# A second strip of the matrix turned on the chip, the units that need no load spread anew, and fewer whole units

### What is the reference?

```python
h = relu(layernorm(x))
coefs = exp(-evals * clip(t[0], 1e-8))[:, None]
x = x + adj @ (coefs * (adj.T @ h))              # "spectrum", then "diffuse"
h = relu(layernorm(x))
w = where(adj < 1, exp(-(1/adj - 1)**2 / (2 * 0.5**2)), 0)
out = x + w @ (h @ W + B)                        # "message"
```

### What does the change do?

Chunk 1's rows are tiles 4 to 7. Of the strip that segment 0 reads, their units are now turned by TensorE as well, just ahead of units 4 to 7 ("far"), copied by ScalarE two to four units later into slots 8 to 11 of `own`, and used as four diffuse units of chunk 1 that aren't loaded. They stand in segment 1. The eight own units left ahead of the end of the spectrum stand at other places (two, four and two in segments 1 to 3), and four own units lie among the loaded units of chunk 1. In segment 0, tiles 10, 12, ... 30 are split and no longer whole.

```diff
--- before.py
+++ after.py
@@ -50,6 +50,26 @@
 SPECTRUM, DIFFUSE, MESSAGE = "spectrum", "diffuse", "message"
+FAR_CHUNK = 1
+FAR_TILES = range(BLOCK * FAR_CHUNK, BLOCK * (FAR_CHUNK + 1))
+FAR_STRIPS = (0,)
+FAR_PLACES = {0: (4, 5, 6, 7)}
+FAR_EARLY = {0: [(1, at) for at in (14, 17, 21, 24)]}
+FAR_MEMORY = {0: 8}
+FAR_BANKS = (0, 6, 2, 0)
+FAR_LAGS = {0: (2, 3, 3, 4)}
+def strip_groups(q):
+    return range(GROUPS // STRIPS * q, GROUPS // STRIPS * (q + 1))
+FAR_GROUPS = [g for q in FAR_STRIPS for g in strip_groups(q)]
 def stream():
@@ -59,10 +79,18 @@
             units += [(SPECTRUM, f, i, q) for q in range(bank // PIECES, (bank + count) // PIECES)]
             if (f, at) in OWN_EARLY:
                 units.append((DIFFUSE, 0, OWN_EARLY.index((f, at))))
-    early = len(OWN_EARLY)
-    units += [(DIFFUSE, 1, g) for g in range(early)]
-    units += [(DIFFUSE, 0, g) for g in range(early, GROUPS)]
-    units += [(DIFFUSE, 1, g) for g in range(early, GROUPS)]
+            for q in FAR_STRIPS:
+                if (f, at) in FAR_EARLY[q]:
+                    units.append((DIFFUSE, FAR_CHUNK, strip_groups(q)[FAR_EARLY[q].index((f, at))]))
+    known = GROUPS - GROUPS // STRIPS
+    later = iter(range(len(OWN_EARLY), known))
+    for g in BETWEEN:
+        units.append((DIFFUSE, 1, g))
+        if g in OWN_AMONG:
+            units.append((DIFFUSE, 0, next(later)))
+    units += [(DIFFUSE, 0, g) for g in range(known, GROUPS)]
+    units += [(DIFFUSE, 1, g) for g in range(known, GROUPS)]
     for m in range(2, CHUNKS):
         for g in range(GROUPS):
             units.append((DIFFUSE, m, g))
@@ -74,34 +102,43 @@
 def tile_order(f):
-    order = list(range(TILES))
-    if f > 0:
-        order = order[BLOCK:]
-        for i in range(BLOCK):
-            order.insert(OWN_FROM + OWN_SPACE * i, i)
-    return order
+    placed = {OWN_FROM + OWN_SPACE * i: i for i in range(BLOCK)} if f > 0 else {}
+    if f in FAR_STRIPS:
+        placed |= dict(zip(FAR_PLACES[f], FAR_TILES))
+    others = iter(i for i in range(TILES) if i not in placed.values())
+    return [placed[at] if at in placed else next(others) for at in range(TILES)]
 OWN_FROM, OWN_SPACE = 10, 5
 TILE_ORDER = [tile_order(f) for f in range(len(SEGMENTS))]
-OWN_EARLY = [(f, at) for f in (1, 2, 3) for at in (14, 18, 22, 26)]
+OWN_EARLY = [*((1, at) for at in (19, 28)), *((2, at) for at in (4, 10, 18, 26)), *((3, at) for at in (10, 22))]
+BETWEEN, OWN_AMONG = (4, 5, 7, 8, 9, 6, 10, 11), (5, 8, 9, 10)
 MESSAGES_IN = {3: 0, 4: 1, 5: 2, 6: 3}
 UNITS = stream()
 AT = {unit: u for u, unit in enumerate(UNITS)}
 SEG_END = [AT[SPECTRUM, f, TILE_ORDER[f][-1], (bank + count) // PIECES - 1] for f, (bank, count) in enumerate(SEGMENTS)]
 H_END = SEG_END[-1]
+CHUNK_START = [min(AT[DIFFUSE, m, g] for g in range(GROUPS)) for m in range(CHUNKS)]
 CHUNK_END = [AT[DIFFUSE, m, GROUPS - 1] for m in range(CHUNKS)]
 OWN_AT = [AT[DIFFUSE, 0, g] for g in range(GROUPS)]
 LAST = CHUNKS - 1
 TURNED_STRIPS = STRIPS - 1
+TURNED_GROUPS = TURNED_STRIPS * GROUPS // STRIPS
+LAST_STRIP = GROUPS - GROUPS // STRIPS
 OWN_LOADS = {118: 12, 128: 13, 138: 14, 146: 15}
 KEPT = [u for u, unit in enumerate(UNITS) if unit[0] == SPECTRUM and unit[2] < BLOCK and unit[3] < TURNED_STRIPS]
 KEPT_BY_DVE = (1,)
+FAR = [AT[SPECTRUM, q, i, q] for q in FAR_STRIPS for i in FAR_TILES]
+FAR_COPY = [AT[SPECTRUM, q, i, q] + lag for q in FAR_STRIPS for i, lag in zip(FAR_TILES, FAR_LAGS[q])]
+FAR_LAST = {FAR_MEMORY[q]: AT[DIFFUSE, FAR_CHUNK, strip_groups(q)[-1]] for q in FAR_STRIPS}
 KEEP_BANKS = ((2, 0, 6), (2,), (2,), (2,))
 END = len(UNITS)
@@ -112,7 +149,7 @@
-WHOLE_TILES = ((*range(10), *range(10, 32, 2)), (), (), ())
+WHOLE_TILES = ((*range(10),), (), (), ())
 WHOLE_GROUPS = (6,)
@@ -143,7 +180,11 @@
 LO_SWITCH = H_END + 3
-LOADED = [u for u, unit in enumerate(UNITS) if unit[0] != MESSAGE and not is_own(u)]
+def is_far(u):
+    return UNITS[u][0] == DIFFUSE and UNITS[u][1] == FAR_CHUNK and UNITS[u][2] in FAR_GROUPS
+LOADED = [u for u, unit in enumerate(UNITS) if unit[0] != MESSAGE and not is_own(u) and not is_far(u)]
 NTH_LOADED = {u: n for n, u in enumerate(LOADED)}
 MORE_RAW = 2
@@ -271,7 +312,7 @@
     nc = bass.Bass("TRN2", target_bir_lowering=False, dynamic_dma_scratch_size=256)
     adj_nat = nc.dram_tensor("adj_nat", [STRIPS, TILES, P, UNIT], F32, kind="ExternalInput").ap()
     adj_t = nc.dram_tensor("adj_t", [LAST, GROUPS, P, UNIT], F32, kind="ExternalInput").ap()
-    own_t = nc.dram_tensor("own_t", [GROUPS // STRIPS, P, UNIT], F32, kind="ExternalInput").ap()
+    own_t = nc.dram_tensor("own_t", [GROUPS - TURNED_GROUPS, P, UNIT], F32, kind="ExternalInput").ap()
     x_in = nc.dram_tensor("x_in", [CHUNKS // 2, P, 2 * BLOCK, C], F32, kind="ExternalInput").ap()
     evals = nc.dram_tensor("evals", [P, TILES], F32, kind="ExternalInput").ap()
     t_in = nc.dram_tensor("t_in", [P, 1], F32, kind="ExternalInput").ap()
@@ -339,6 +380,8 @@
     raw_here = [sem(f"raw_here{i}") for i in range(RAW + MORE_RAW)]
     own_here = sem("own_here")
     own_turned = sem("own_turned")
+    far_turned = sem("far_turned")
+    far_kept = sem("far_kept")
     dve_kept = sem("dve_kept")
     act_kept = sem("act_kept")
     hi_done = sem("hi_done")
@@ -457,14 +500,17 @@
         if UNITS[u][0] == MESSAGE:
             return own[:, PARTS * UNITS[u][1] + UNITS[u][2], :]
+        if is_far(u):
+            strip, at = divmod(UNITS[u][2], GROUPS // STRIPS)
+            return own[:, FAR_MEMORY[strip] + at, :]
         return own[:, UNITS[u][2], :] if is_own(u) else raw_of(u)
     def wait_own(eng, g):
         strip = g * STRIPS // GROUPS
-        if strip == TURNED_STRIPS:
-            eng.wait_ge(own_here, 16 * (g - TURNED_STRIPS * GROUPS // STRIPS + 1))
+        if strip >= TURNED_STRIPS:
+            eng.wait_ge(own_here, 16 * (g - TURNED_GROUPS + 1))
             return
         last = max(n for n, u in enumerate(KEPT) if UNITS[u][3] == strip)
         by_dve = sum(n <= last for n in KEPT_BY_DVE)
@@ -487,6 +533,19 @@
         return rows_of[:, :, i * P:(i + 1) * P], \
             ps[:, keep_bank(n):keep_bank(n) + PIECES, :].rearrange("p b (t n) -> p (b t) n", n=P)
+    def far_place(n):
+        strip, i = FAR_STRIPS[n // BLOCK], n % BLOCK
+        rows_of = own[:, FAR_MEMORY[strip]:FAR_MEMORY[strip] + GROUPS // STRIPS, :]
+        return rows_of.rearrange("p g (t n) -> p (g t) n", t=PIECES)[:, :, i * P:(i + 1) * P], \
+            ps[:, FAR_BANKS[n]:FAR_BANKS[n] + PIECES, :].rearrange("p b (t n) -> p (b t) n", n=P)
+    def wait_far_bank(eng, bank, n):
+        before = [k for k in range(n) if FAR_BANKS[k] == bank]
+        if before:
+            eng.wait_ge(far_kept, before[-1] + 1)
     def wait_source(eng, u):
         if UNITS[u][0] == MESSAGE:
@@ -494,6 +553,9 @@
         elif is_own(u):
             wait_own(eng, UNITS[u][2])
+        elif is_far(u):
+            eng.wait_ge(far_kept, BLOCK * (FAR_STRIPS.index(UNITS[u][2] * STRIPS // GROUPS) + 1))
         else:
             eng.wait_ge(raw_here[RAW_SLOT[NTH_LOADED[u]]], 16 * RAW_USE[NTH_LOADED[u]])
@@ -555,11 +617,11 @@
                                  x_in[c // 2, :, at:at + count * BLOCK, :]).then_inc(x_here[c], 16)
                 if u in OWN_LOADS:
                     g = OWN_LOADS[u]
-                    if g == min(OWN_LOADS.values()):
+                    if g == LAST_STRIP:
                         sp.wait_ge(unit_used, SEG_END[0] + 1)
                         sp.wait_ge(h_ready, CHUNKS)
-                    sp.dma_start(own[:, g, :], own_t[g - TURNED_STRIPS * GROUPS // STRIPS]).then_inc(own_here, 16)
+                    sp.dma_start(own[:, g, :], own_t[g - TURNED_GROUPS]).then_inc(own_here, 16)
                 if u == EVALS_AT:
                     for dst, src in ((ev_sb, evals), (t_sb, t_in)):
                         sp.dma_start(dst[:, :], src).then_inc(evals_here, 16)
@@ -569,7 +631,7 @@
                 kind = UNITS[u][0]
                 if kind == MESSAGE:
                     continue
-                if is_own(u):
+                if is_own(u) or is_far(u):
                     continue
                 n = NTH_LOADED[u]
                 before = RAW_BEFORE[n]
@@ -581,6 +643,9 @@
                     if before in KEPT:
                         sp.wait_ge(own_turned, KEPT.index(before) + 1)
+                    if before in FAR:
+                        sp.wait_ge(far_turned, FAR.index(before) + 1)
                 if kind == SPECTRUM:
                     src = adj_nat[UNITS[u][3], UNITS[u][2]]
                 else:
@@ -643,9 +708,17 @@
                     act.wait_ge(centred, c + 1)
                     nc.scalar.activation(block_of(node_hi, c), block_of(h, c), ACT.Copy).then_inc(h_hi_ready, 1)
+                for n in range(len(FAR)):
+                    if FAR_COPY[n] == u:
+                        act.wait_ge(far_turned, n + 1)
+                        nc.scalar.activation(*far_place(n), ACT.Copy).then_inc(far_kept, 1)
```

(22 more changed lines are left out.)

### Where does the old version spend its time?

The page is one execution under the profiler, slowest core; times in us unless marked ns, Lnnn a source line. Parts: engine busy times, 40 slices in busy tenths (PEclk is TensorE's granted clock), DMA queues, the critical chain, the costliest instruction groups (busy, mean ns, idle before and its releaser), DMA issues.

```text
span 432.3 us, 7411 instructions; the slowest of 8 cores (429.3 to 432.5 us)
## 1 busy us (share of the span) xinstructions
PE 415.2 (96%) x1906; PEld 323.6 (75%) x1906; DVE 358.7 (83%) x507; ACT 349.1 (81%) x438; POOL 0.9 (0%) x9
## 2 busy tenths in 40 slices
PE   1999999999999999999999899999999999999997
PEld 1545667778888878887777587787878888787796
DVE  1547647998999997999998899988998989899931
ACT  2566657789999988989888798779999889989821
POOL 0000000000000000000000000000000000000000
PEclk9999999999999999999999999999999999999999
DMA  7999999999999999999999999999999999999000
GB/s 196 326 338 338 316 332 337 345 304 332 342 339 309 330 332 342 321 340 330 345 311 338 340 289 325 326 311 345 329 340 319 346 326 340 305 340 333 29 2 25
DMA packets 36760, 130.92 MB, mean 303 GB/s; under 512 B 4336, under 2 KB 4848, under 8 KB 36720
## 3 DMA queue, kind: packets, MB, share of 16 engines
q1 hardware_dynamic: 36720, 130.45, 91.7%
HBM read 130.17 MB, written 0.26 MB: 302 GB/s over the span
## 4 chain that ended last, share of the span: by engine, by line
PE 73%; DMA 13%; DVE 6%; issue 4%; ACT 3%; DVEq 0%; ACTq 0%; SPq 0%
PE ps L931 18%; PE ps L925 17%; PE ps L926 17%; PE ps L918 10%; DMA raw<-adj_nat 9%; PE ps L901 7%; DMA raw<-adj_t 3%; PE ps L946 2%; DVE s_lo L835 2%; DVE lo_slot L835 1%; DMA x<-x_in 1%; PE ps L858 1%; ACT hi L705 1%; DVE s_lo L795 1%; DVE own L829 1%
## 5 line engine op out<-in xcount | busy, mean ns | idle before, releaser
L705 ACT ACTIVATE hi<-raw 128x1024 fp32r<-128x1024 f32 x194 | 199.9, 1052 | 42.1 <-DMA raw<-adj_nat 22.1
L925 PE MATMUL ps<-hi,s_hi 128*128 128x512 f32 x240 | 97.8, 408 | 0.0
L926 PE MATMUL ps<-hi,s_lo 128*128 128x512 f32 x240 | 93.7, 390 | 0.0
L925 PE MATMUL ps<-hi,node_hi 128*128 128x512 f32 x214 | 89.1, 416 | 0.0
L835 DVE TENSOR_TENSOR lo_slot<-raw,hi 128x1024 fp32r<-128x1024 f32 x66 | 80.4, 1219 | 6.5 <-ACT hi L705 5.2
L926 PE MATMUL ps<-hi,node_lo 128*128 128x512 f32 x214 | 83.5, 390 | 0.0
L835 DVE TENSOR_TENSOR more_lo<-raw,hi 128x1024 fp32r<-128x1024 f32 x57 | 68.9, 1217 | 10.5 <-ACT hi L705 7.5
L925 PEld LDWEIGHTS ps<-hi,s_hi 128*128 128x128 f32 x240 | 45.1, 188 | 10.9 <-issue 2.0
L926 PEld LDWEIGHTS ps<-hi,s_lo 128*128 128x128 f32 x240 | 45.1, 188 | 10.4 <-issue 1.6
L835 DVE TENSOR_TENSOR s_lo<-raw,hi 128x1024 fp32r<-128x1024 f32 x36 | 43.9, 1220 | 6.2 <-ACT hi L705 4.6
L925 PEld LDWEIGHTS ps<-hi,node_hi 128*128 128x128 f32 x214 | 40.2, 188 | 10.6 <-issue 2.9
(11 more groups left out here) (75 smaller groups left out, 470.4 us busy)
## 6 DMA issues: line engine op xcount, KB each, us to landing
raw<-adj_nat SPq DMA_DIRECT2D x128, 512.0 KB, 11.9
raw<-adj_t SPq DMA_DIRECT2D x94, 512.0 KB, 14.3
more_raw<-adj_t SPq DMA_DIRECT2D x18, 512.0 KB, 14.5
own<-own_t SPq DMA_DIRECT2D x4, 512.0 KB, 13.4
x<-x_in SPq DMA_DIRECT2D x3, 512.0 KB, 11.8
x<-x_in SPq DMA_DIRECT2D x2, 256.0 KB, 6.4
out<-x SPq DMA_DIRECT2D x2, 128.0 KB, 1.7
w_sb<-w_in SPq DMA_DIRECT2D x1, 64.0 KB, 10.1
```

The costliest lines, as they stand in the source:

```text
L705: nc.scalar.activation(hi_of(u), source(u), ACT.Copy).then_inc(hi_done, 1)
L925: nc.tensor.matmul(ps[:, bank, :], still_hi[:, tile, :], moving, start=first, stop=False)
L926: nc.tensor.matmul(ps[:, bank, :], still_lo[:, tile, :], moving, start=False, stop=False)
```

### How fast was the old version?

| | |
|---|---|
| time, median of 3 | 434.04 us (434.03 to 434.55) |
| profiled execution, and its span on the slowest core | 434.76 us, 432.3 us |
| TensorE (PE) busy | 415.2 us, 96% |
| VectorE (DVE) busy | 358.7 us, 83% |
| ScalarE (ACT) busy | 349.1 us, 81% |
| loads of 512 KB: adj_nat, adj_t, own_t | 128, 112, 4 |
| moved by DMA | 130.92 MB |
| split on ScalarE, one unit (L705) | 1052 ns |
| low part on VectorE, one unit (L835) | about 1220 ns |

### Faster or slower?

Run time went up by 1.0%.

The changed kernel takes 438.89 us (median of 4 runs, 438.26 to 439.36) against 434.03 us for the kernel before beside it: a ratio of 1.0105, 95% interval 1.0084 to 1.0126. It is about 4.9 us slower, where 432.5 us (429.0 to 436.5) had been forecast. Measured again later, the same pair gave 438.26 and 434.49 us, 1.0083 (1.0059 to 1.0107).

A forecast was written before the change was run, and what follows sets the result against it. The prediction took the DMA engines and TensorE as nearly full, with gain only where TensorE starves. TensorE's 0.5 us and 1.5 us of stalls make 2.0, against 0.5 in segment one: 434.0 - 2.0 + 0.5 = 432.5 us, range 429.0 to 436.5.

The forecast's parts named there:

- The price of the extra splits: First segment, units 10 to 31: added VectorE and ScalarE work, crowded between the layer norm's steps, costs 0.5 us.
- the bad case: Layer norm and all splits make ScalarE and VectorE slower than the loads; TensorE about 3 us late, 437 us.
- TensorE's own work: Four sets of transposes add 3.5 us, eleven whole units becoming split take off 4.0 us: 0.5 us net gain.
- The starved stretch: From 210 to 250 us, where TensorE loses about 3.6 us, units needing no load give about 1.5 us back.
- The strongest way to the other side: Layer norm plus splits outlast loads, later weight work meets busy VectorE; TensorE 3 us late, nothing recovered: 437 us.
- all of slower: Chance that the changed kernel is slower than the kernel before: 0.30, against faster 0.50 and within 0.2% 0.20.

### Why was the prediction wrong?

**The main cause.** The kernel became slower because eleven units of the first segment, which TensorE used to do alone, now need a high part from ScalarE and a low part from VectorE while these two engines also compute the layer norm. With those eleven units whole again and all else of the change kept, the kernel took 432.65 us against 438.26 us on the same chip: 5.6 us, more than the whole loss of 3.8 us there. TensorE was busy 23.60 us from 40 to 70 us with them split, and 30.00 us with them whole. In the kernel before, splitting them and changing nothing else put the end of the segment 6.8 us later in the traces (79.5 against 72.7 us, two chips), but cost only 0.34% of the time, about 1.5 us.

**The price of the extra splits.** The prediction had the right mechanism and the wrong size, and this is the step that failed: it put the extra work of VectorE and ScalarE in segment 0 at 0.5 us, and it measured 5.6 us. It added 13.4 us to VectorE and some 15.6 us to ScalarE, saw 47.5 and 53.2 us in a window of 60, and charged only 0.5 us, with TensorE 3 us late in the bad case. That compared a mean over a window with the window's length. The crowded part was units 10 to 31, and there a block of four units costs VectorE four low parts of 1.22 us, 0.86 + 0.38 us of statistics, 0.69 us of the nodes' low part and about 0.6 us of small steps, 7.4 us in all; ScalarE needs 4 x 1.05 + 2.77 = 7.0 us. Neighbouring steps overlap a little in the trace, so the busy time of one round is less, 6.81 and 6.47 us (third and fourth engine of this row):

```profile
46.51:55.24 8.73, 6.48 (x24) 4.19 (x24) 6.81 (x19) 6.47 (x11) 0.00 (x0) 1.00 0.98 305
```

Four loads of 0.524 MB at 330 GB/s take 6.4 us, TensorE 4 x 1.36 = 5.4 us. So both engines are behind the loads, by the busy times only just. The round measured was 8.73 us, longer than either: they wait for each other.

**Why neither engine is full.** In the hole ScalarE was busy 24.44 and VectorE 23.02 of 30 us. ScalarE's step for the next block's variance waits for VectorE's statistics, which stand behind a low part; ScalarE's splits stand behind that step and its four normalizing passes, and VectorE's next low part waits for a split. From 40 to 70 us ScalarE idled 4.4 us ahead of two of these steps:

```profile
L681 ACT ACTIVATE ln_var<-mv,eps_sb 128x4 f32<-128x4 f32 x2 | 0.6, 298 | 4.4 <-DVE mv L810 4.4
```

The dependence isn't new; what is gone is the slack beside it. In the kernel before, ScalarE's splits waited 10.8 us in this window for data to land. With the eleven units whole and all else of the change kept, ScalarE still idled 3.6 us for VectorE's statistics, but another 4.7 us for data, and TensorE didn't wait at all.

The Trainium skill, PSUM — Partial Sum Buffer, under "Engine vs sequencer instructions", states that the queues of ScalarE and VectorE are strict FIFO. The trace agrees: ScalarE's variance step starts at 47.93 us after 2.08 us of waiting for VectorE, and the splits queued behind it only at 50.69 us, though no split in this window waited for data.

```profile
47.93 0.30 ACT L681 ACTIVATE ln_var<-mv,eps_sb 128x4 f32<-128x4 f32 x1 [2.08 <-DVE mv L810]
...
50.69 3.89 ACT L778 ACTIVATE hi<-raw 128x1024 fp32r<-128x1024 f32 x4
```

Shortening only VectorE's low parts in eight of the units moved the segment's end by about 1 us (80.1 against 81.1 us, two chips) and the round of these units to 7.79 us. Shortening the work of both engines moved the end by 3.5 us, the round to 7.04 us and the time by 4.5 us. So VectorE alone doesn't explain the delay. ScalarE's part alone was never shortened, so whether it would have done as much as both isn't shown.

**TensorE's own work.** The prediction took 0.5 us off for it: 3.5 us more for turning a second strip instead of loading it, and 4.0 us less because a split unit takes TensorE 1.36 instead of 1.72 us. The 4.0 us never showed in the time. In segment 0 TensorE has to wait for the parts of the split units, and the segment ended 6.3 us later with the eleven units split than with them whole (81.4 against 75.1 us, same chip). Turning the strip made the segment 2.4 us longer (75.1 against 72.7 us with the strip loaded, units whole), less than the 3.5 us forecast.

**The starved stretch.** The prediction expected 1.5 us from fewer stalls between 210 and 250 us and nothing from 300 to 400 us. The place was right and the size too small. From the last turn of the spectrum (233.3 us in the kernel before) to the end, the changed kernel takes 3.7 us less, and the windows from 300 to 400 us are unchanged. This gain was real, and the delay of segment 0 was larger.

**What the parts are worth beside each other.** With the eleven units whole the kernel is 1.84 us faster than before (434.49 to 432.65 us). That this time is almost the 432.5 us forecast is luck: the forecast counts 4.0 us of TensorE time that whole units don't save. The 1.84 us is made of larger and opposite terms. The new order of the units alone, with the second strip loaded and the old whole units kept, took 437.94 us, 3.45 us more than before: segments 1 to 3 then hold four more loads and took 167.4 instead of 160.6 us, at a DMA share of 1.00 with TensorE waiting for loads, and the rest of the kernel took 3.5 us less. Turning the strip under that order took off 5.3 us, close to the 6.4 us of four loads, and segments 1 to 3 fell to 159.5 us. So most of what the saved transfer gives only makes good what the new order had taken; against the kernel before, segments 1 to 3 are 1.1 us shorter.

The 5.6 us of the splits is also a price beside the rest of this change and not a fixed one. With the new order and the strip loaded, the kernel took 1.0081 (1.0050 to 1.0113) of the kernel before with the units split and 1.0092 (1.0058 to 1.0126) with them whole, on two chips: no cost to be seen. The other way round, turning the strip took off 5.3 us with the units whole and nothing to be seen with them split (1.0083 against 1.0081). A likely reason is that where the loads set the pace and go on through the hole, TensorE catches up later: from 40 to 70 us the DMA share was 0.99 to 1.04 with the strip loaded and the units split, and 0.92 in the changed kernel. No run isolates this. The turned strip and the splits under the old order weren't tried either, so what the new order costs beside them isn't shown.

**Why the last stage helped.** From the last turn of the spectrum to the end the kernel before takes 199.2 us, and all kernels with the new order 195.5 to 195.8 us; the one with the old order and fewer whole units took 199.0 us at a granted clock of 1.00. So it is the new order, and not the clock of 0.83 seen from 240 to 250 us in the trace before. In the old order TensorE starves from 5 to 15 us behind the last turn, in the new one it doesn't. The kernel before, the old order with fewer whole units, and the new order with the whole units kept:

```profile
238.30:248.30 10.00, 8.04 (x26) 5.12 (x25) 8.85 (x10) 8.52 (x10) 0.00 (x0) 0.87 0.99 313
```

```profile
243.70:253.70 10.00, 8.23 (x32) 5.30 (x31) 9.28 (x10) 8.80 (x11) 0.00 (x0) 1.00 0.99 340
```

```profile
239.60:249.60 10.00, 9.88 (x40) 6.88 (x39) 10.00 (x12) 10.00 (x12) 0.00 (x0) 1.00 1.00 331
```

Between the first and the third that is 1.8 of the 3.4 us; the rest wasn't located. Which place does it, the mixing of own units among chunk 1 or the later weight work, wasn't tried and stays open.

**The strongest way to the other side** named the right cause, layer norm and splits together, and 437 us, still 1.9 us short. It had TensorE 3 us late where segment 0 came 8.4 us late, and nothing recovered where 3.7 us were. The prediction gave it too little weight, 0.30 for all of slower, and a range that ended at 436.5 us.

### What carries over to other kernels?

When work moves from one engine to a pair that feed each other, take the steps of one repeating block, add them for each engine, and compare each sum with the block's load time; a mean over the whole stage hides the crowded half. If each engine's queue holds a step that waits for the other's, the round can be longer than either engine's work (here 8.73 us for 6.8 and 6.5 us). A saved transfer paid here where the transfer set the pace, and not where other engines did. So take a combined change apart, and put each part back with the others in place as well as alone: here a part worth 5.3 us was hidden by one that cost 5.6 us, and turning the strip was worth nothing to be seen until the splits were gone.

### What did the runs show of the hardware that was not expected?

The same kernel took 434.03, 434.49 and 438.90 us on the three sets of runs, on at least two chips. The granted clock was the same, 1.00. The kernel with the eleven units whole has a trace on two of these chips: on the one with 438.90 us segments 1 to 3 took 166.3 us (74.4 to 240.7) with TensorE waiting for loads, on the other 159.5 us, and the windows from 10 to 250 us average 321 against 325 GB/s at DMA shares of 0.98 to 1.01. So slightly slower loads are the likely reason, though no run isolates it. Times are therefore compared on one chip only, and ratios with the kernel before across chips: with the eleven units whole the ratio was 0.9944 on that chip and 0.9960 on the other, though the times were 436.48 and 432.65 us.
